# Keys by token turned from the copied keys, values projected alone, two groups at a time

### Which function is being tuned?

```python
q, k, v = (x @ Wq), (x @ Wk), (x @ Wv)       # x: (16, 512, 128); 16 heads of 32
def step(carry, qkv):                        # gamma = 0.99, over 512 tokens
    S_K, C_QV, G = carry
    C_prev = gamma * C_QV
    k_C  = einsum('bhk,bhkv->bhv', k_t, C_prev)
    G    = gamma * G + k_t[..., :, None] * k_C[..., None, :]
    S_K  = gamma * S_K + k_t[..., :, None] * k_t[..., None, :]
    C_QV = C_prev + q_t[..., :, None] * v_t[..., None, :]
    o_t  = einsum('bhk,bhkv->bhv', q_t, S_K @ C_QV - G)
x = x + layernorm(attn(layernorm(x)))        # attn ends in @ Wo
h = silu(x W1 s1) * (x W2 s2);  h = gelu(h H1);  h = gelu(h H2)
x = x + layernorm(h W3 s3)                   # feed-forward of layernorm(x)
```

### Which lines change?

The "kv" fill is replaced by two fills that each handle a pair of groups. "v" projects the values of two groups (6 products of 256 columns, as one "kv" had); "kx" turns the copied keys `kt` of two groups into keys by token with four 128x128 transposes. ScalarE copies each into its part of `kkv`, 512 elements for each partition. The key half of the by-token weights is neither loaded nor split: three pieces of projection weights instead of four. The fills of the first slots, and the splits between them, come in another order.

```diff
+NPAIR = NG // 2
-FIRST_PROJ = (0, 1, 0, 1, 1, 2, 2, 3)
-FIRST_ORDER = [("qk", 0), ("qk", 1), ("kv", 0), ("kv", 1)]
-SECOND_LATER = {LN1: 2, XT: 2, PROJ: 2, PROJ + 1: 2, PROJ + 2: 1, PROJ + 3: 1, PROJ + 4: 1}
+FIRST_PROJ = (0, 0, 1, 2, 1, 2, 3, 3)
+FIRST_ORDER = [("qk", 0), ("qk", 1), ("kx", 0), ("qk", 2), ("qk", 3), ("v", 0), ("kx", 1), ("v", 1)]
+SECOND_LATER = {LN1: 2, XT: 2, PROJ: 2, PROJ + 1: 1, PROJ + 2: 1, PROJ + 3: 1}
...
-        for g in range(NG):
-            steps += [("qk", g, PROJ + 2 * g), ("kv", g, PROJ + 2 * g + 1)]
+        for p in range(NPAIR):
+            steps += [("qk", 2 * p, PROJ + 4 * p), ("qk", 2 * p + 1, PROJ + 4 * p + 1), ("kx", p, PROJ + 4 * p + 2), ("v", p, PROJ + 4 * p + 3)]
...
-        pieces = [(w, pair, i) for i in range(2) for w, pair in ((w_qk, wqk), (w_kv, wkv))] + [(w_1, w1, 0), (w_2, w2, 0)]
+        pieces = [(w_qk, wqk, 0), (w_qk, wqk, 1), (w_value, wvalue, 0), (w_1, w1, 0), (w_2, w2, 0)]
...
@@ TensorE: outputs
+                if cu == 0:
+                    pe.wait_ge(s_vc, NPAIR * u + g // 2 + 1)
                 pe.wait_ge(s_wt, n + 1)
...
@@ TensorE: fills
-                elif kind == "kv":
+                elif kind == "v":
                     if u == 0:
-                        pe.wait_ge(s_split, 2 if n < 2 else 4)
+                        pe.wait_ge(s_split, 3)
                     pe.wait_ge(s_xlo, u + 1)
                     for c in range(NCU):
-                        m = three(f_2[f][:, c, :], part_of(xt, c * P, (c + 1) * P), part_of(wkv, 2 * P * n, 2 * P * (n + 1)))
-                    m.then_inc(s_kv, 1)
+                        m = three(f_2[f][:, c, :], part_of(xt, c * P, (c + 1) * P), part_of(wvalue, 2 * P * n, 2 * P * (n + 1)))
+                    m.then_inc(s_v, 1)
+                elif kind == "kx":
+                    pe.wait_ge(s_kt, NG * u + 2 * n + 2)
+                    for g in range(2):
+                        for c in range(NCU):
+                            m = nc.tensor.transpose(f_2[f][:, g, cols(c)], kt[:, u % 2, 2 * n + g, cols(c)], ident)
+                    m.then_inc(s_kx, 1)
...
@@ ScalarE: fills
-                    v = f_2[f].rearrange("p c (k d) -> p c k d", k=2)
-                    fn(kkv[:, u % 2, n, :, 1:3, :], v, ACT.Copy).then_inc(s_kvc, 1)
+                    fn(kkv[:, u % 2, 2 * n:2 * n + 2, :, 2, :], f_2[f].rearrange("p c (g d) -> p g c d", g=2), ACT.Copy).then_inc(s_vc, 1)
...
+                    fn(kkv[:, u % 2, 2 * n:2 * n + 2, :, 1, :], f_2[f].rearrange("p g (c d) -> p g c d", c=NCU), ACT.Copy).then_inc(s_kxc, 1)
...
@@ ScalarE: slots
-                    if f == (0, "xt", 0):
+                    if f == (0, "qk", 1):
                         high_half(1)
-                    if f == (0, "qk", 1):
+                    if f == (0, "kx", 0):
                         high_half(2)
-                    if f == (0, "kv", 0):
-                        high_half(3)
...
@@ VectorE: slots
                 if slot == 0:
-                    low_half(2)
-                    low_half(3)
+                    low_half(1)
...
@@ VectorE: slots, behind the xt fill of unit 0
                         ts(tri, decay_row[0][:, 0:P], below, None, ALU.is_ge).then_inc(s_tri, 1)
-                        low_half(1)
                 if slot == 0:
+                    low_half(2)
                     moments(*norms(1)[0])
...
@@ GpSimd: slots
-                    if kind == "kv":
+                    if kind == "kx":
+                        for g in (2 * n, 2 * n + 1):
...
+                            tt(kkv[:, u % 2, g, :, 0, :], kkv[:, u % 2, g, :, 1, :], kappa[:, at:at + NCU].unsqueeze(2).to_broadcast([P, NCU, P]),
+                               ALU.mult).then_inc(s_kk, 1)
```

More of the change, by code:

```diff
@@ L149, in constants, with build @@
     return np.concatenate([out[n].reshape(P, w) for n, w in TABLES], 1).astype(np.float32)
-def build(nc, x, w_qk, w_kv, w_o, w_1, w_2, h_1, h_2, w_3, scales, f_3, t_first, t_rows, t_gains, t_late, out):
+def build(nc, x, w_qk, w_value, w_o, w_1, w_2, h_1, h_2, w_3, scales, f_3, t_first, t_rows, t_gains, t_late, out):
     with ExitStack() as ctx:
@@ L162, in halves @@
             return sb(name + "_hi", [P, n], F32R), sb(name + "_lo", [P, n], F32R)
-        wqk, wkv = halves("wqk", 8 * P), halves("wkv", 2 * 512)
+        wqk, wvalue = halves("wqk", 8 * P), halves("wvalue", 512)
         w1, w2 = halves("w1", HID), halves("w2", HID)
@@ L233, in build @@
         s_qk, s_kt, s_qs = sem("qk_ready"), sem("kt_copied"), sem("q_scaled")
-        s_kv, s_kvc, s_kk = sem("kv_ready"), sem("kv_copied"), sem("k_scaled")
+        s_v, s_vc = sem("v_ready"), sem("v_copied")
+        s_kx, s_kxc, s_kk = sem("k_turned"), sem("k_copied"), sem("k_scaled")
         s_a, s_m = sem("scores_ready"), sem("scores_masked")
@@ L251, in build @@
             "qk": lambda u, n: [(s_qs, NG * u + n + 1)],
-            "kv": lambda u, n: [(s_kvc, NG * u + n + 1)],
+            "v": lambda u, n: [(s_vc, NPAIR * u + n + 1)],
+            "kx": lambda u, n: [(s_kxc, NPAIR * u + n + 1)],
             "wo": lambda u, n: [(s_yc, u + n + 1) if n == 0 else (s_ln["ln2a"], LN_STEPS["ln2a"] * (U + 1))],
@@ L269, in build @@
         spare = kkv[:, 1].rearrange("p g c k d -> p (g c k d)")
-        stages = [spare[:, i * W:(i + 1) * W] for i in range(4)]
+        stages = [spare[:, i * W:(i + 1) * W] for i in range(3)]
         stages += [flat(gel2[:])[:, i * W:(i + 1) * W] for i in range(2)] + [flat(pre[:])[:, i * W:(i + 1) * W] for i in range(2)]
@@ L278, in build @@
         assert len(raw) == len(stages)
-        NRAW, NPROJ = len(raw), 4
+        NRAW, NPROJ = len(raw), 3
         OE_STAGED, X2_STAGED = NPROJ + 6, NPROJ + 8
@@ L468, in fill @@
                     if u == 0:
-                        pe.wait_ge(s_split, 1 if n < 2 else 3)
+                        pe.wait_ge(s_split, n // 2 + 1)
                     pe.wait_ge(s_xlo, u + 1)
@@ L565, in fill @@
                     if u:
-                        act.wait_ge(s_kv, NG * u)
+                        act.wait_ge(s_qk, NG * u)
+                        act.wait_ge(s_v, NPAIR * u)
                         act.wait_ge(s_xlo, u)
@@ L581, in fill @@
                     fn(kt[:, u % 2, n], f_2[f][:, 1, :], ACT.Copy).then_inc(s_kt, 1)
-                elif kind == "kv":
-                    act.wait_ge(s_kv, NG * u + n + 1)
+                elif kind == "v":
+                    act.wait_ge(s_v, NPAIR * u + n + 1)
                     if u >= 2:
-                        act.wait_ge(s_o, ITEMS * (u - 2) + NG + n + 1)
+                        act.wait_ge(s_o, ITEMS * (u - 2) + NG + 2 * n + 2)
                     elif u == 1 and n == 0:
                         act.wait_ge(s_split, NPROJ)
-                    v = f_2[f].rearrange("p c (k d) -> p c k d", k=2)
-                    fn(kkv[:, u % 2, n, :, 1:3, :], v, ACT.Copy).then_inc(s_kvc, 1)
+                    fn(kkv[:, u % 2, 2 * n:2 * n + 2, :, 2, :], f_2[f].rearrange("p c (g d) -> p g c d", g=2), ACT.Copy).then_inc(s_vc, 1)
+                elif kind == "kx":
+                    act.wait_ge(s_kx, NPAIR * u + n + 1)
+                    if u >= 2:
+                        act.wait_ge(s_pd, ITEMS * (u - 2) + NG + 2 * n + 2)
+                    elif u == 1 and n == 0:
+                        act.wait_ge(s_split, NPROJ)
+                    fn(kkv[:, u % 2, 2 * n:2 * n + 2, :, 1, :], f_2[f].rearrange("p g (c d) -> p g c d", c=NCU), ACT.Copy).then_inc(s_kxc, 1)
                 elif kind == "wo" and n == 0:
@@ L931, in _ @@
                 for u, kind, n in fills(slot):
-                    if kind == "kv":
[L933 to L938, removed]
+                    if kind == "kx":
+                        pool.wait_ge(s_kxc, NPAIR * u + n + 1)
+                        at = (u % HALVES) * NCU
+                        for g in (2 * n, 2 * n + 1):
+                            if u >= 2:
+                                pool.wait_ge(s_pd, ITEMS * (u - 2) + NG + g + 1)
+                            tt(kkv[:, u % 2, g, :, 0, :], kkv[:, u % 2, g, :, 1, :], kappa[:, at:at + NCU].unsqueeze(2).to_broadcast([P, NCU, P]),
+                               ALU.mult).then_inc(s_kk, 1)
                 if slot == 16:
@@ L951 @@
     a = {n.removeprefix("L0_"): np.asarray(v) for n, v in inputs.items()}
-    wq, wk, wv = (a[f"attn_W{n}"].reshape(D, NG, P) for n in "qkv")
+    wq, wk = (a[f"attn_W{n}"].reshape(D, NG, P) for n in "qk")
     def pieces(w):
@@ L958 @@
         "w_qk": pieces(np.stack([wq, wk], 2).reshape(D, 8 * P)),
-        "w_kv": pieces(np.stack([wk, wv], 2).reshape(D, 2 * 512)),
+        "w_value": a["attn_Wv"][None],
         "w_o": np.roll(a["attn_Wo"].reshape(NG, 4, DK, D), 1, 1).reshape(H * DK, D),
```

### What does the profiler show before the change?

One profiled execution on the slowest core, in us unless ns is written; L12 is line 12 of the kernel. 1 busy time (PEld: TensorE's weight loads), 2 busy tenths in 40 slices (PEclk: granted clock), 3 DMA queues, 4 the chain that ended last, 5 costly groups with the idle time before them and its releaser, 6 DMA issues.

```text
span 184.3 us, 8420 instructions; the slowest of 8 cores (181.9 to 184.3 us)
## 1 busy us (share of the span) xinstructions
PE 173.2 (94%) x3600; PEld 149.7 (81%) x3600; DVE 133.2 (72%) x418; ACT 103.3 (56%) x262; POOL 36.5 (20%) x72
## 2 busy tenths in 40 slices
PE   7979999999999999999999999999999999999930
PEld 2568888888888787889899888898888779999920
DVE  2578786898688998767896435964999698685741
ACT  3364677667756437454746447647513658889300
POOL 1023113422314330310222113110221112001110
PEclk9999999999999999999999999999999999999995
DMA  3852622250102000000000000000000000000001
GB/s 100 230 197 68 163 66 66 72 150 13 20 4 60 4 4 5 0 4 5 5 4 0 4 4 4 4 5 4 4 4 30 4 4 0 4 2 28 4 32 32
DMA packets 5111, 6.49 MB, mean 35 GB/s; under 512 B 592, under 2 KB 3152, under 8 KB 5072
## 3 DMA queue, kind: packets, MB, share of 16 engines
q1 hardware_dynamic: 5072, 5.91, 11.6%
HBM read 5.39 MB, written 0.52 MB: 32 GB/s over the span
## 4 chain that ended last, share of the span: by engine, by line
PE 81%; DVE 7%; issue 3%; DMA 3%; ACT 1%; SPq 1%; POOLq 0%; POOL 0%; DVEq 0%
PE ps L328 13%; PE ps L329 13%; PE ps L374 9%; PE ps L434 8%; PE ps L422 7%; PE ps L361 6%; PE ps L327 6%; PE ps L402 4%; PE ps L487 4%; DMA kkv<-w_kv 3%; PE ps L393 2%; PE ps L513 2%; PE ps L409 2%; PE ps L378 1%; PE ps L344 1%
## 5 line engine op out<-in xcount | busy, mean ns | idle before, releaser
L916 POOL TENSOR_TENSOR root<-ve,minus_half 128x2 f32<-128x2 f32 (+1 forms) x18 | 12.1, 672 | 68.1 <-DVE ve L741 45.8
L854 DVE TENSOR_TENSOR pm<-ps,tri 128x512 f32<-128x512 f32 x32 | 22.0, 687 | 2.6 <-PE ps L434 1.6
L861 DVE TENSOR_TENSOR wt<-ps,tri 128x512 f32<-128x512 f32 x32 | 21.8, 680 | 0.0
L374 PE MATMUL ps<-pm,kkv 128*32 128x128 f32 x512 | 20.6, 279 | 0.2
L657 ACT ACTIVATE pds<-ps 128x320 f32<-128x320 f32 (+1 forms) x32 | 13.5, 421 | 11.9 <-PE ps L374 6.6
L937 POOL TENSOR_TENSOR kkv<-kkv,table 128x256 f32<-128x256 f32 x16 | 10.4, 649 | 42.5 <-ACT kkv L589 40.7
L589 ACT ACTIVATE kkv<-ps 128x512 f32<-128x512 f32 x16 | 9.6, 598 | 16.0 <-PE ps L329 16.0
L844 DVE TENSOR_TENSOR pds<-pds,table 128x128 f32<-128x128 f32 x32 | 9.5, 298 | 11.3 <-ACT pds L657 11.1
L374 PEld LDWEIGHTS ps<-pm,kkv 128*32 128x32 f32 x512 | 12.1, 109 | 6.5 <-issue 5.8
L422 PE MATMUL ps<-qs,kt 32*128 32x128 f32 x256 | 16.1, 321 | 1.2 <-DVE qs L790 1.2
L328 PE MATMUL ps<-gel_lo,wh_hi 128*128 128x256 f32 x64 | 15.7, 285 | 0.2 <-DVE pre L799 0.2
(11 more groups left out here) (132 smaller groups left out, 499.2 us busy)
## 6 DMA issues: line engine op xcount, KB each, us to landing
kkv<-w_qk SPq DMA_DIRECT2D x2, 256.0 KB, 4.7
kkv<-w_kv SPq DMA_DIRECT2D x2, 256.0 KB, 6.2
gel<-w SPq DMA_DIRECT2D x2, 256.0 KB, 7.0
pre<-h SPq DMA_DIRECT2D x2, 256.0 KB, 3.3
oe<-h SPq DMA_DIRECT2D x2, 256.0 KB, 4.3
x<-h SPq DMA_DIRECT2D x2, 256.0 KB, 2.9
out<-outt SPq DMA_DIRECT2D x4, 128.0 KB, 2.6
x_all<-x SPq DMA_DIRECT2D x2, 128.0 KB, 4.4
```

What stands on the lines that cost most here:

```text
L374: m = mm(x_v[rows(h), cols(part)], kkv[:, b, g, cu, part, rows(h)], pm[:, n % 2, h, :], start=(c == 0 and part == 0), stop=True, skip_grou ...
L854: tt(pm[:, n % 2], a_v, lower, ALU.mult).then_inc(s_m, 1)
L861: tt(wt[:, n % 2], w_v, lower, ALU.mult).then_inc(s_wt, 1)
L916: tt(root[:, i, cs], ve[:, i, cs], minus_half[:, cs], ALU.pow).then_inc(s_root[name], 1)
```

### How long did it take before?

| what | before |
|---|---|
| time, median of 3 runs | 184.92 us (184.56 to 186.11) |
| the profiled execution: its time, its span | 186.13 us, 184.3 us |
| TensorE matmul busy | 173.2 us (94%), 3600 instructions |
| TensorE weight load busy (overlaps) | 149.7 us (81%) |
| VectorE busy | 133.2 us (72%) |
| ScalarE busy | 103.3 us (56%) |
| GpSimd busy | 36.5 us (20%) |
| chain that ended last, by engine | PE 81%, DVE 7%, issue 3%, DMA 3% |
| granted TensorE clock, cores | 0.985 to 0.996 of full speed |

### What did the forecast say?

TensorE was taken to bound the kernel wherever the change acts. Fills saving 2.1 us plus 0.9 us at the start made 3.0 us: 184.9 - 3.0 = 181.9 us, range 180.3 to 184.2.

### Did it help?

The edit hardly moved the run time (-0.36%).

| what | before | changed |
|---|---|---|
| time, median of 20 runs each | 184.58 us | 184.01 us |
| ratio to before | | 0.9964, 95% interval 0.9949 to 0.9978 |
| the profiled execution: its time, its span | 186.13, 184.3 us | 184.22, 182.4 us |
| TensorE busy | 173.2 us | 171.4 us |
| VectorE busy | 133.2 us | 134.3 us |

What follows compares the result with a forecast made beforehand.

Steps and rivals of the forecast that it cites:

- the prices of the prediction: TensorE: 0.70 us of products for a kv fill; one more transpose 0.11 us, four 0.44 us.
- A product that goes comes off the time almost whole: TensorE, all units: 16 kv fills (11.2 us) become 8 v (5.6) and 8 kx (3.5), removing 2.1 us.
- The scores start near 9.1 instead of 10.15 us, and of 1.3 us gained by the first p and d products 0.9 are kept: Start: queries' scaling comes sooner; first p and d near 11.9 instead of 13.15 us; 0.9 us counted as saved.
- the limit of slot 1: Slot 1: VectorE, with a low half and the next unit's moments ahead, limits the gain to 0.9 of 1.3 us.
- ScalarE and GpSimd keep their work, copies count only where TensorE waits: Outside the start: as many copies of the same size and as many scalings; copies matter only where TensorE waits.
- strongest way to end slower: Each unit: key chain or a fill's bank makes TensorE wait about 1.2 us, giving 186.7 us; slower by over 1%: 0.07.

### Why was the prediction right in direction and wrong in size?

The main cause of the small gain: the change saves 1.8 us in units 1 to 3 and gives 1.3 us of it back in the first three slots, those of unit 0's projections, chiefly because VectorE, by the order of its work, keeps TensorE waiting there. With unit 0 left as it was the kernel took 182.87 us (1.2% under before), with the change in all units 184.01 us (0.3% under by the medians, 0.4% by the ratio).

A slot is counted here from the start of its score products to that of the next slot's. In slots 0 to 2 TensorE got about 0.5 us less work (0.96 less in slot 0, 0.44 more in slot 2, by the prices of the prediction), yet they took 11.40 us instead of 10.10, so 1.8 us more than the work says. Moving VectorE's two splits of weights forward gave 1.0 us of that back (slots 0 and 1). Another 0.20 us, in slot 2, went when the scaling of the keys was left out. About 0.6 us was not taken out by any run: with both splits moved TensorE still waited 0.52 us for a low half in slot 0, and 0.15 us of slot 2 has no shown cause.

- "A product that goes comes off the time almost whole": right for units 1 to 3. It was read from a stretch at 80 to 100 us, where TensorE is busy for all of 20.00 us. In five slots of units 1 to 3 the only change is that four transposes stand for a projection, and each is 0.31 to 0.32 us shorter. From the fourth score group on the changed kernel is 1.8 us shorter; by the prediction's prices (0.26 us for each of six transposing fills) it would be 1.6. In unit 0 the same rule fails. Slot 0 lost two key and value fills for one transposing fill, about 0.96 us of TensorE work, and became 0.08 us shorter, since TensorE then sat idle for 0.94 us until a low half of weights was there.
- "The scores start near 9.1 instead of 10.15 us, and of 1.3 us gained by the first p and d products 0.9 are kept": this is the step that failed, in two ways. First, the wait that it took away was read on the slowest core, where the by-token weights landed late: from the first projection product to the scores that core took 2.89 us, the others 1.89 to 2.66 with a median over all of 2.07, and the changed kernel takes 1.88. So the start had about 0.2 us to give on a typical core, and not the 1.05 us that were read. The 9.1 us fits that one core (7.26 + 1.88 us); in the profile after, its first product came at 7.72 and the scores at 9.60.
- Second, nothing of the lead was kept. On the slowest core p and d started at 12.50 instead of 13.15 us, but the same products of slot 1 at 16.27 against 16.32. The prediction named VectorE as the limit of slot 1, and mis-sized it by looking at its work alone: VectorE has two splits between the first masks and the next ones, as before, yet it idled for 1.50 us in front of the third group's queries, with the value weights' split queued behind them. Moving that one split in front of the idle time took slot 1 back from 3.77 to 3.16 us and the kernel to 183.24 us. Making the other split ahead of the first masks as well took slot 0 from 3.60 to 3.22 us and the kernel to 182.63 us.
- "ScalarE and GpSimd keep their work, copies count only where TensorE waits": the amount is the same, the place is not. The keys by token now come at the end of a chain (copy, transposes, copy of two groups, scaling), and slot 2 waited for it: without the scaling that slot fell from 4.04 to 3.84 us. This is the chain that the prediction gave as its strongest way to end slower, at 1.2 us for each unit; it was real, and cost some 0.2 us in one slot. The scaling had a second effect, which the prediction did not name: two small operations of VectorE's layer norm took 0.60 and 0.54 us beside it instead of 0.15 and 0.16, and without it slot 8 was 0.24 us shorter.

The prediction counted on 1.4 us less for the start and unit 0 together. It got about 1.1 us more: 1.3 us in the first three slots, against 0.2 us less ahead of them. With 1.8 us saved behind them, a typical core should be 0.7 us quicker. The spans of the cores bear that out: their median was 182.05 us over the 22 runs of the kernel before that were taken beside the experiments, and 181.5 us over the 20 of the changed kernel, and the slowest core had 182.8 and 182.2. The time fell by 0.6 us (0.4 to 0.9). The measured 184.01 us lies 2.1 us above the forecast, and only just within the stated range.

What stays open: some cores lose another 0.2 to 1.0 us at a place that changes from core to core, mostly between the tenth and the thirteenth score group. In the profiled execution before, four cores lost 0.3 to 0.65 us there and two others 0.87 us ahead of it; after, two cores lost 0.8 and 1.0 us. The slowest core before also took 1.3 us or more longer behind the last score group than the others (43.1 us against 41.3 to 41.9). The profile names nothing that these waits ended on. That a bank holds slot 2's last 0.15 us wasn't tried alone.

### What carries over to other kernels?

Price work taken off the busiest engine slot by slot, and take full credit only in slots where that engine has no wait of its own; at the start of a kernel, write out the order of the engine that prepares its operands, and look at a wait for first data on all cores before counting on its end: here it was 1.0 us on the profiled core and 0.2 us on a typical one. In an in-order engine a preparation placed behind an instruction that waits costs that wait, though the engine is busy only three quarters of the time (VectorE 74% here): look for its idle gap and put the work in front of it. Replacing a projection by transposes of what is already there saves TensorE time, but puts the result at the end of a longer chain, so it pays where the chain has slots to spare.

### What did the runs show of the hardware?

- Small VectorE operations with two SBUF operands stretched when a GpSimd operation ran beside them: 0.60 and 0.54 us instead of 0.15 and 0.16, with the GpSimd scaling from 37.99 to 39.18 us, and back to 0.15 and 0.16 when the scaling was taken out. The Trainium skill, "SBUF — State Buffer", section "SBUF: two separate sides", says that a VectorE instruction with two SBUF inputs and a GpSimd instruction that reads SBUF share one pair of ports, and that the first of them holds it for the whole instruction. The trace agrees with that: the second of the two ends at 39.19 us, with the scaling.
- Four fp32 transposes of 128x128 in a row take 0.41 to 0.42 us of TensorE from their start to that of a float32r product behind them, though one alone is listed with 0.27 us. That product is followed by the next after 0.20 us instead of 0.12, which adds 0.08 us for the change of operand type.
- Most steps between score groups repeat within 0.02 us from core to core and from kernel to kernel where nothing differs, which makes one trace a finer instrument than the times, whose 95% intervals in the experiments are 0.4 to 0.7% wide. The start and the stray losses of single cores don't repeat, and have to be compared over all cores and several executions.
